# Putting the four sequence positions of a block innermost, and adding the first bias once

## The chip, the cores and the metric

The kernel runs on one core of one Trainium2 chip. The time is device microseconds of one execution; the runs before gave a median of 1297.45 us over three (1296.06 to 1299.17). Everything is float32, and nearly all matrix products are taken as three passes over a "high" and a "low" part of each operand (float32r tiles), so that most tensors are written twice: ScalarE writes the high part (a rounded copy), VectorE the low part (whole minus high).

## The reference, cut to what matters

Input `x` is 128 sequences (batch) of 32 positions of 512 features. Two layers follow each other:

```python
def layer0(x):
    y = conv(x, lengths)                 # along the 512 features, one kernel per position, masked
    base = y @ W_base.T + b_base         # <- the bias b_base of this layer
    gate = softmax(y @ W_gate.T); thr = sigmoid(y @ W_thr + b_thr) / 8
    w = relu(gate - thr); w = w / sum(w)
    moe = 2 * einsum('ner,ne,eor', y @ A_w.T, w, B_w)      # 8 experts of rank 16
    return base + moe

def layer1(x):
    z = x @ base_weight.T + base_bias + lora(x, adapter of this sequence)
    return down(silu(gate(z)) * up(z))   # 512 -> 1792 -> 512, weights scaled by low-rank products

x1  = x + layer0(x)
out = x1 + layer1(x1)
```

`b_base` is therefore part of `x1`, and `x1` is used twice: as input of layer 1 and as the residual that is added at the end.

## The kernel before, in words

**Two stages.** Layer 0 and the scaling of the layer 1 weights run first, to about 306 us; layer 1 then runs in four groups of 32 sequences, some 245 us each.

**Stage one** walks over the 32 positions `s`, in 8 blocks of 4. A position is called a head `h = 4b + j`. Per step TensorE issues, in program order: the convolution of position `s` (12 matmuls into `ps_conv`), the mixture of an earlier output tile (3 into `ps_base`), `lora_and_gates(s-1)` (8 matmuls into `ps_ag`, lines 1380 and 1382), once per block four transposes of the weighted expert vectors (`ps_th`, line 1409), a few matmuls that build scaling tiles for the layer 1 weights (`ps_scale`), and one output tile of the base product (12 into `ps_base`). In `lora_and_gates` the stationary operand, 128 columns that LDWEIGHTS brings in, is a slice of `yt_r`, the convolved and masked input of one position; the moving operand is the small weight `ag_r` of 276 or 138 columns. So each of its 8 matmuls has a weight load of its own.

VectorE issues per step: `u_low(s+1)` (low part of the next position's input), `mask_y(s)`, `make_x1(s-6)` (adds `x` to a finished output tile, line 1051), `y_low(s)`, `add_low_part(s-1)`, once per block the 13 small gate operations, and the scaling of two weight tiles. ScalarE issues `u_high(s+1)`, `y_high(s)` and a copy of half of `ps_ag`. Each engine works strictly in this order; semaphores tie them.

**Around it.** When position 18's weight tiles are scaled and stored (SyncE stores them after `conv(19)`), GpSimd gathers the layer 1 adapters with 32 indirect DMAs into `a_first`; ScalarE and VectorE meet the first of them in step 24. Steps 22 to 31 scale the 14 chunks of the down weight, which pass through four staging slots (load, scale, store, load the next). At the end of the stage the last two blocks of `x1` go from SBUF straight into layer 1's input (`late_high` on ScalarE, line 723; `late_low` on VectorE, line 1133); the earlier ones go through DRAM (`xt_high`, line 719; `xt_low`, line 1127).

**Layouts before.** `xa` (the input) is `[p, slot, k, 4 heads, 128 sequences]` and `yt_r` is `[p, part, k, 4 heads, 128 sequences]`: the 128 values of one head are adjacent. `x1t` and everything in layer 1 orders the 64 tokens of a block and a group half as (head, sequence).

**The bias before.** `b_base` (`bias0`) is not in `x1t`. It is added wherever `x1` is read: in `xt_high` and `late_high` (as the activation's bias), in `xt_low` and `late_low` (as the scalar of a scalar_tensor_tensor), and in `evacuate` (line 1208), the last step of the output.

Of the kernel before, what the change touches and what calls it, by code (L numbers as in the profile page):

```python
# [14 lines left out]
P = 128  # L15
# [13 lines left out]
HB = 4  # L29
# [47 lines left out]
def build(nc, t):  # L77
    ctx = ExitStack()
    with ctx:
# [11 lines left out]
        gu = [place(n, [P, KD, HID], F32, o) for n, o in (("gate_w", 0), ("up_w", 28672))]  # L91
        xa = place("xa", [P, XSLOTS, KD, HB, P], F32, 57344)
        comb = place("comb", [P, 2, 4, 2 * P], F32, 81920)
# [6 lines left out]
        small = place("small", [P, 256], F32, 149824)  # L100
        yt_r = [place(f"yt_r{n}", [P, 2, KD, HB, P], F32R, o) for n, o in ((0, 106496), (1, 150848))]
        ut_r = place("ut_r", [P, 2, 2, DIM], F32R, 167232)
# [223 lines left out]
        def head_of(v, j):  # L326

            return v[:, :, j, :]

        def by_block(v):  # L330

            return v.rearrange("p (k b) -> p k b", b=P)

        def unit_cols(v, u):

            return v.rearrange("p (h b) -> p h b", b=HS)[:, :, 8 * (u % 2):8 * (u % 2 + 1)]

# [33 lines left out]
        def _(sp):  # L371
# [11 lines left out]
            def load_x(b):  # L383
                sp.dma_start(xa[:, b % XSLOTS].rearrange("p j h b -> p (j h b)"), x_t[b]
                             ).then_inc(x_in[b % XSLOTS], 16)
# [135 lines left out]
            for n in range(4):  # L521
                sp.wait_ge(s_dout[n], 16 * (4 if n < 2 else 3))
            sp.wait_ge(xl_split, 2 * KD)
            for g in range(NG):
# [120 lines left out]
        def _(act):  # L645
            def high(out, in_):
                return act.activation(out, in_, ACT.Copy)  # L647
# [28 lines left out]
            def u_high(h):  # L676
                b, j = divmod(h, HB)
                act.wait_ge(x_in[b % XSLOTS], 16 * (b // XSLOTS + 1))
                wait(act, conv_done, h - 1)
                high(by_block(ut_r[:, h % 2, 0]), head_of(xa[:, b % XSLOTS], j)).then_inc(ut_hi, 1)  # L680

            def y_high(h):
                b, j = divmod(h, HB)
                act.wait_ge(ym_done, h + 1)
                wait(act, base_done, KD * (b - 1))
                if h == HB:
                    act.wait_ge(s_wsp, 2)
                high(head_of(yt_r[b % 2][:, 0], j), by_block(ym[:])).then_inc(yt_hi, 1)

# [26 lines left out]
            def xt_high(g, half, k):  # L716
                act.wait_ge(xt_in, 16 * (2 * g + half + 1))
                n = NB if g else NB - 2
                act.activation(xt_r[g % 2][:, 0, half, k, 0:n * HB * HS].rearrange("p (b n) -> p b n", b=n),
                               xt[g % 2][:, 0:n, k, :], ACT.Identity, bias=bias0[:, k:k + 1]).then_inc(xt_hi, 1)  # L720

            def late_high(b, k):
                act.activation(xt_r[0][:, 0, :, k, b * HB * HS:(b + 1) * HB * HS], x1t[:, b % 2, 0:2, k],
                               ACT.Identity, bias=bias0[:, k:k + 1]).then_inc(xl_hi, 1)

# [28 lines left out]
            act.wait_ge(x1_done, HB * (NB - 1))  # L754
            for k in range(KD):
                late_high(NB - 2, k)
            hwt_high(NB - 1)
            for k in range(KD):
                act.wait_ge(x1_done, HB * (NB - 1) + k + 1)
                late_high(NB - 1, k)  # L760

# [130 lines left out]
        def _(dve):  # L892
# [109 lines left out]
            def u_low(h):  # L1002
                dve.wait_ge(ut_hi, h + 1)
                b, j = divmod(h, HB)
                low(by_block(ut_r[:, h % 2, 1]), head_of(xa[:, b % XSLOTS], j), by_block(ut_r[:, h % 2, 0])
                    ).then_inc(ut_done, 1)
# [48 lines left out]

# [74 lines left out]
            def late_low(b, k):  # L1130
                dve.wait_ge(xl_hi, KD * (b - NB + 2) + k + 1)
                part = [xt_r[0][:, i, :, k, b * HB * HS:(b + 1) * HB * HS] for i in range(2)]
                dve.scalar_tensor_tensor(part[1], x1t[:, b % 2, 0:2, k], bias0[:, k:k + 1], part[0].bitcast(F32),
                                         ALU.add, ALU.subtract).then_inc(xl_split, 1)

# [33 lines left out]
            for k in range(KD):  # L1169
                xt_low(0, 1, k)  # L1170
            for k in range(KD):
                late_low(NB - 2, k)
            hwt_low(NB - 1)
# [3 lines left out]
            for k in range(KD):  # L1177
                make_x1(HB * (NB - 1) + k)
                late_low(NB - 1, k)

# [151 lines left out]
        def _(pe):  # L1332
# [52 lines left out]

            def base(n):
                b, o = divmod(n, KD)
                if n == 0:
                    pe.wait_ge(s_wsp, 2)
                if b == NB - 1 and o >= 2:  # L1390
                    pe.wait_ge(s_wmul, 2 * NGU + CH)
                else:
                    wait(pe, x1_done, n - 1)
                split3(base_bank(n)[:], [[base_r[:, part, k, o * P:(o + 1) * P] for part in range(2)] for k in range(KD)],
                       [[yt_r[b % 2][:, part, k].rearrange("p h b -> p (h b)") for part in range(2)]
                        for k in range(KD)],
                       stop=False).then_inc(base_done, 1)
# [57 lines left out]
            def lora_h(g, u):  # L1455
# [27 lines left out]
            def lora_out(g, half, o):  # L1483
                for u in (2 * half, 2 * half + 1):
# [181 lines left out]
```

## Time and profile before

| what | value |
|---|---|
| median of the runs | 1297.45 us |
| the profiled execution | 1297.45 us, of which its span is 1295.6 us |
| TensorE busy | 1216.7 us (94%) |
| VectorE busy | 828.4 us (64%) |
| ScalarE busy | 500.8 us (39%) |
| TensorE on the chain that ended last | 84% |
| VectorE on it | 5% |

The busy shares are averages over both stages. The chain that ended last is followed back from the last instruction, at each step to what released it; an engine's share of it says how much of the span that engine set. In the 40 slices of the page TensorE shows 9 (90% or more) nearly everywhere; the dips are at the start, at about 230 us, and at the change from stage one to stage two.

### The profile page before, as it was taken

Reading aid. Unit: us, or ns where it says so; the run is one execution under the profiler, and the core shown is the slowest. Engines: PE = TensorE matmul, PEld = TensorE weight load, DVE = VectorE, ACT = ScalarE, POOL = GpSimd, SP = SyncE. Lnnn points to the kernel's source line nnn. Section 1 sums busy time; section 2 is a strip of 40 time slices with the busy share of each in tenths; the row PEclk is TensorE's granted clock in tenths of the full one; section 3 lists DMA queues with packets and bytes.
Section 4 is the critical chain, followed back from the end, with each engine's and each line's share of the span. In section 5 each row is a group of like instructions: output and inputs, shape, how many; then the busy total and the mean of one; then the engine's idle time right before and its main releaser. Section 6 shows DMA issues by size and latency. Waiting matters only on the chain.

```text
span 1295.6 us, 15715 instructions
## 1 busy us (share of the span) xinstructions
PE 1216.7 (94%) x5832; PEld 1022.7 (79%) x5832; DVE 828.4 (64%) x1310; ACT 500.8 (39%) x877; POOL 215.5 (17%) x221
## 2 busy tenths in 40 slices
PE   0689999799999999999999999999999999999998
PEld 0578888687878888887888888878888887888886
DVE  8477666465576675637666675476676637667653
ACT  0432222133543345535334453443435525343442
POOL 5034327200300001612000034200000610000000
PEclk9899999899999999999999999999999999999999
DMA  9376777664132325522232544132335621232342
GB/s 300 114 248 215 248 257 233 205 230 170 49 114 82 113 90 195 200 77 74 90 106 91 176 165 151 51 102 94 101 102 180 198 94 45 95 114 90 114 130 82
DMA packets 99341, 180.87 MB, mean 140 GB/s; under 512 B 9281, under 2 KB 59585, under 8 KB 93506
## 3 DMA queue, kind: packets, MB, share of 16 engines
q1 hardware_dynamic: 86498, 164.13, 38.8%
q0 software_dynamic: 5376, 8.40, 2.1%
q10 hardware_dynamic: 7392, 7.34, 1.8%
q8 instruction: 47, 0.77, 0.2%
q14 instruction: 28, 0.23, 0.1%
HBM read 146.39 MB, written 33.46 MB: 139 GB/s over the span
## 4 chain that ended last, share of the span: by engine, by line
PE 84%; DVE 5%; POOL 2%; ACTq 2%; issue 2%; DMA 2%; ACT 1%; SPq 0%; DVEq 0%; POOLq 0%
PE bank_c L1338 20%; PE bank_a L1338 20%; PE bank_d L1338 20%; PE bank_b L1338 14%; PE ps_base L1338 5%; PE ps_conv L1338 3%; POOL a_first L606 2%; ACTq L653 2%; PE ps_ag L1380 1%; DMA down_scratch<-dstage 1%; PE ps_scale L1418 0%; PE ps_scale L1338 0%; DVE w_r L895 0%; DVE x1t L1051 0%; DVE u L1281 0%
## 5 line engine op out<-in xcount | busy, mean ns | idle before, releaser
L895 DVE TENSOR_TENSOR w_r<-raw,w_r 128x512 fp32r<-128x512 f32 x308 | 208.3, 686 | 36.5 <-ACT w_r L647 36.5
L647 ACT ACTIVATE w_r<-raw 128x512 fp32r<-128x512 f32 x308 | 183.8, 621 | 67.3 <-PE bank_b L1338 50.1
L606 POOL DMA_INDIRECT low_raw<-in_lora_a,ia_u x96 | 101.3, 1055 | 605.3 <-DVE at_r L895 510.0
L1338 PE MATMUL bank_c<-z_r,w_r 128*128 128x512 f32 x672 | 161.9, 390 | 6.4 <-DVE u L1281 6.4
L1338 PE MATMUL bank_a<-z_r,w_r 128*128 128x512 f32 x672 | 161.7, 390 | 1.2 <-ACT s L844 1.2
L1338 PE MATMUL bank_d<-z_r,w_r 128*128 128x512 f32 x672 | 161.4, 389 | 0.0
L1338 PEld LDWEIGHTS bank_c<-z_r,w_r 128*128 128x128 f32 x672 | 125.9, 188 | 34.0 <-issue 8.0
L1338 PEld LDWEIGHTS bank_a<-z_r,w_r 128*128 128x128 f32 x672 | 125.8, 188 | 27.5 <-issue 1.6
L1338 PEld LDWEIGHTS bank_d<-z_r,w_r 128*128 128x128 f32 x672 | 126.2, 188 | 26.2
L895 DVE TENSOR_TENSOR act_r<-act,act_r 128x512 fp32r<-128x512 f32 x112 | 77.1, 691 | 86.0 <-ACT act_r L647 85.7
L647 ACT ACTIVATE act_r<-act 128x512 fp32r<-128x512 f32 x112 | 69.9, 628 | 105.4 <-PE bank_b L1338 63.9
L1338 PE MATMUL ps_base<-yt_r,base_r 128*128 128x512 f32 x360 | 90.8, 402 | 13.2 <-DVE x1t L1051 13.2
L1338 PEld LDWEIGHTS ps_base<-yt_r,base_r 128*128 128x128 f32 x360 | 67.1, 192 | 28.5 <-DVE x1t L1051 14.7
L1338 PE MATMUL bank_b<-act_r,w_r 128*128 128x512 f32 x336 | 85.3, 389 | 0.0
L1338 PE MATMUL bank_a<-act_r,w_r 128*128 128x512 f32 x336 | 85.3, 389 | 0.0
L1338 PE MATMUL bank_c<-act_r,w_r 128*128 128x512 f32 x336 | 85.3, 389 | 0.0
L1338 PE MATMUL bank_d<-act_r,w_r 128*128 128x512 f32 x336 | 85.3, 389 | 0.0
L1338 PE MATMUL bank_b<-z_r,w_r 128*128 128x512 f32 x336 | 80.7, 389 | 0.0
L1275 DVE TENSOR_TENSOR u<-s,bank_b 128x1024 f32<-128x1024 f32 x28 | 34.2, 1220 | 61.7 <-PE bank_b L1338 61.7
L1338 PEld LDWEIGHTS bank_b<-z_r,w_r 128*128 128x128 f32 x336 | 63.1, 188 | 13.1
L1338 PEld LDWEIGHTS bank_c<-act_r,w_r 128*128 128x128 f32 x336 | 63.1, 188 | 13.1
L1338 PEld LDWEIGHTS bank_b<-act_r,w_r 128*128 128x128 f32 x336 | 63.1, 188 | 13.1
(228 smaller groups left out, 1717.8 us busy)
## 6 DMA issues: line engine op xcount, KB each, us to landing
raw<-gate_up_scratch SPq DMA_DIRECT2D x28, 1024.0 KB
raw<-gate_up_scratch SPq DMA_DIRECT2D x28, 768.0 KB, 4.3
toep<-kernel_scratch SPq DMA_DIRECT2D x32, 512.0 KB, 4.3
raw<-down_scratch SPq DMA_DIRECT2D x16, 1024.0 KB
raw<-down_scratch SPq DMA_DIRECT2D x16, 768.0 KB, 4.7
xa<-in_x_t SPq DMA_DIRECT2D x8, 1024.0 KB, 7.6
x_scratch<-x1t SPq DMA_DIRECT2D x8, 1024.0 KB, 6.5
res<-x_scratch SPq DMA_DIRECT2D x8, 1024.0 KB, 6.5
```

The costliest lines, as they stand in the source:

```text
L606: pool.indirect_dma_start(dst, None, t["lora_a"], bass.IndirectOffsetOnAxis(ap=ia_u[:, sample:sample + 1], axis=0)).then_inc(a_in, 16)
L647: return act.activation(out, in_, ACT.Copy)
L653: act.dma_start(gu[m][:, :, cols], t[name].rearrange("(k p) i -> p k i", p=P)[:, :, cols]).then_inc(s_big, 16)
L895: return dve.tensor_tensor(out, whole, high_.bitcast(F32), ALU.subtract)
L1275: dve.tensor_tensor(u2[:], s1[:], BB[:], ALU.add).then_inc(u2_made, 1)
L1338: last = pe.matmul(out, wk[a], xk[b], start=start and n == 0, stop=stop and n == total - 1, skip_group_check=more)
L1380: pe.matmul(ps_ag[:, 0:2 * AGW], yt_r[b % 2][:, 0, k, j], ag_r[:, k].rearrange("p s n -> p (s n)"), start=k == 0, stop=False)
```

## The change

The order of tokens is turned round. `xa` and `yt_r` become `[p, ..., k, 128 sequences, 4 heads]`, and all later tensors order tokens as (sequence, head); the host lays out the input and reads the output to match. The 512 values of one head are then four elements (16 bytes) apart, in one long row, instead of four adjacent rows of 128. Where one head is addressed (`head_of`), accesses therefore step by 16 bytes: the read in `u_high` and in `u_low`, the write in `y_high` and in `y_low`, `y_low`'s read of the high part, and the weight loads of `lora_and_gates`. The transposes write `ps_th` with the same step. Whole-block accesses (`base`, `make_x1`, the stores) stay contiguous, and a unit of eight sequences in layer 1 becomes runs of 32 elements where it was runs of 8.

The bias is added once, in `make_x1`, which becomes a scalar_tensor_tensor. The bias goes out of `xt_high`, `xt_low`, `late_high`, `late_low` and `evacuate`, and block 6 of the late part is split by group half (two instructions of 256 elements) instead of by feature tile (four of 128).

The order of VectorE in one step of stage one (positions 6 and up; `yt_r<-ym` is `y_low`, `ut_r<-xa` is `u_low`), before:

```order
L1051 TENSOR_TENSOR x1t<-ps_base,xa 128x4x8x16 [waits mixture_done]
L895 TENSOR_TENSOR yt_r<-ym,yt_r 128x4x128 [waits y_high]
L1059 TENSOR_TENSOR ag_sum<-ag_sum,ps_ag 128x138 [waits lora_and_gates_copied]
L1109 TENSOR_TENSOR gate_w<-gate_w,ps_scale 128x2x256 [waits scale_tile_full] x2
L895 TENSOR_TENSOR ut_r<-xa,ut_r 128x512 [waits u_high]
```

and in the changed kernel:

```order
L1043 SCALAR_TENSOR_TENSOR x1t<-ps_base,bias,xa 128x8x64 [waits mixture_done]
L887 TENSOR_TENSOR yt_r<-ym,yt_r 128x512 [waits y_high]
L1051 TENSOR_TENSOR ag_sum<-ag_sum,ps_ag 128x138 [waits lora_and_gates_copied]
L1101 TENSOR_TENSOR gate_w<-gate_w,ps_scale 128x2x256 [waits scale_tile_full] x2
L887 TENSOR_TENSOR ut_r<-xa,ut_r 128x512 [waits u_high]
```

Nothing has moved; the first row has become another operation, and the forms differ. A step between elements does not show in such a row. TensorE's rows of the stage are the same in both kernels.

VectorE at the end of stage one, from the last blocks of `x1` on (`xt_r<-x1t` is `late_low`), before:

```order
L1051 TENSOR_TENSOR x1t<-ps_base,xa 128x4x8x16 [waits mixture_done]
L1127 SCALAR_TENSOR_TENSOR xt_r<-xt,bias,xt_r 128x384 [waits x1_high] x4
L1133 SCALAR_TENSOR_TENSOR xt_r<-x1t,bias,xt_r 128x2x64 [waits last_x1_high] x4
L895 TENSOR_TENSOR hwt_r<-ps_th,hwt_r 128x512 [waits h_high]
L895 TENSOR_TENSOR proj_r<-proj_raw,proj_r 128x512 [waits proj_high] x4
L1051 TENSOR_TENSOR x1t<-ps_base,xa 128x4x8x16 [waits x1_out1,mixture_done]
L1133 SCALAR_TENSOR_TENSOR xt_r<-x1t,bias,xt_r 128x2x64 [waits last_x1_high]
```

and in the changed kernel:

```order
L1043 SCALAR_TENSOR_TENSOR x1t<-ps_base,bias,xa 128x8x64 [waits mixture_done]
L887 TENSOR_TENSOR xt_r<-xt,xt_r 128x384 [waits x1_high] x4
L887 TENSOR_TENSOR xt_r<-x1t,xt_r 128x4x64 [waits last_x1_high] x2
L887 TENSOR_TENSOR hwt_r<-ps_th,hwt_r 128x512 [waits h_high]
L887 TENSOR_TENSOR proj_r<-proj_raw,proj_r 128x512 [waits proj_high] x4
L1043 SCALAR_TENSOR_TENSOR x1t<-ps_base,bias,xa 128x8x64 [waits x1_out1,mixture_done]
L887 TENSOR_TENSOR xt_r<-x1t,xt_r 128x2x64 [waits last_x1_high]
```

Two of the four instructions on block 6 are gone, and all of them are plain subtractions now; the last pair stands four times in both.

The diff, cut to its core:

```diff
-        xa = place("xa", [P, XSLOTS, KD, HB, P], F32, 57344)
+        xa = place("xa", [P, XSLOTS, KD, P, HB], F32, 57344)
-        yt_r = [place(f"yt_r{n}", [P, 2, KD, HB, P], F32R, o) for n, o in ((0, 106496), (1, 150848))]
+        yt_r = [place(f"yt_r{n}", [P, 2, KD, P, HB], F32R, o) for n, o in ((0, 106496), (1, 150848))]
         def head_of(v, j):
-            return v[:, :, j, :]
-        def by_block(v):
-            return v.rearrange("p (k b) -> p k b", b=P)
+            return v[:, :, :, j].rearrange("p k b -> p (k b)")
         def unit_cols(v, u):
-            return v.rearrange("p (h b) -> p h b", b=HS)[:, :, 8 * (u % 2):8 * (u % 2 + 1)]
+            return v.rearrange("p (n b h) -> p n (b h)", b=HS, h=HB)[:, :, 8 * HB * (u % 2):8 * HB * (u % 2 + 1)]
...
-                high(by_block(ut_r[:, h % 2, 0]), head_of(xa[:, b % XSLOTS], j)).then_inc(ut_hi, 1)
+                high(ut_r[:, h % 2, 0], head_of(xa[:, b % XSLOTS], j)).then_inc(ut_hi, 1)
-                high(head_of(yt_r[b % 2][:, 0], j), by_block(ym[:])).then_inc(yt_hi, 1)
+                high(head_of(yt_r[b % 2][:, 0], j), ym[:]).then_inc(yt_hi, 1)
...
-                act.activation(xt_r[g % 2][:, 0, half, k, 0:n * HB * HS].rearrange("p (b n) -> p b n", b=n),
-                               xt[g % 2][:, 0:n, k, :], ACT.Identity, bias=bias0[:, k:k + 1]).then_inc(xt_hi, 1)
+                high(xt_r[g % 2][:, 0, half, k, 0:n * HB * HS].rearrange("p (b n) -> p b n", b=n),
+                     xt[g % 2][:, 0:n, k, :]).then_inc(xt_hi, 1)
...
-            for k in range(KD):
-                late_high(NB - 2, k)
+            for half in range(2):
+                high(xt_r[0][:, 0, half, :, 384:448], x1t[:, 0, half]).then_inc(xl_hi, 1)
...
-                low(head_of(yt_r[b % 2][:, 1], j), by_block(ym[:]), head_of(yt_r[b % 2][:, 0], j)).then_inc(yt_done, 1)
+                low(head_of(yt_r[b % 2][:, 1], j), ym[:], head_of(yt_r[b % 2][:, 0], j)).then_inc(yt_done, 1)
...
-                dve.tensor_tensor(x1t[:, b % 2, :, o].rearrange("p g (h b) -> p h g b", b=HS),
-                                  base_bank(n)[:].rearrange("p (h g b) -> p h g b", h=HB, b=HS),
-                                  xa[:, b % XSLOTS, o].rearrange("p h (g b) -> p h g b", b=HS), ALU.add
-                                  ).then_inc(x1_done, 1)
+                dve.scalar_tensor_tensor(
+                    x1t[:, b % 2, :, o], base_bank(n)[:].rearrange("p (g n) -> p g n", g=8), bias0[:, o:o + 1],
+                    xa[:, b % XSLOTS, o].rearrange("p (g b) h -> p g (b h)", g=8), ALU.add, ALU.add
+                    ).then_inc(x1_done, 1)
...
-                dve.scalar_tensor_tensor(part[1], xt[g % 2][:, 0:n, k, :], bias0[:, k:k + 1], part[0].bitcast(F32),
-                                         ALU.add, ALU.subtract).then_inc(xt_split, 1)
+                low(part[1], xt[g % 2][:, 0:n, k, :], part[0]).then_inc(xt_split, 1)
...
-                dve.scalar_tensor_tensor(res[:, :, o], OUT_BANK[half][o].rearrange("p (b n) -> p b n", b=NB),
-                                         bias0[:, o:o + 1], res[:, :, o], ALU.add, ALU.add).then_inc(out_made, 1)
+                dve.tensor_tensor(res[:, :, o], OUT_BANK[half][o].rearrange("p (b n) -> p b n", b=NB), res[:, :, o],
+                                  ALU.add).then_inc(out_made, 1)
...
-                    pe.matmul(ps_ag[:, 0:2 * AGW], yt_r[b % 2][:, 0, k, j], ag_r[:, k].rearrange("p s n -> p (s n)"),
+                    pe.matmul(ps_ag[:, 0:2 * AGW], yt_r[b % 2][:, 0, k, :, j], ag_r[:, k].rearrange("p s n -> p (s n)"),
                               start=k == 0, stop=False)
-                    last = pe.matmul(ps_ag[:, 0:AGW], yt_r[b % 2][:, 1, k, j], ag_r[:, k, 0], start=False,
+                    last = pe.matmul(ps_ag[:, 0:AGW], yt_r[b % 2][:, 1, k, :, j], ag_r[:, k, 0], start=False,
                                      stop=k == KD - 1)
...
-                    last = pe.transpose(ps_th[:, j * P:(j + 1) * P], hw[:, j, :], ident[:])
+                    last = pe.transpose(ps_th[:].rearrange("p (b h) -> p b h", h=HB)[:, :, j], hw[:, j, :], ident[:])
```

## Rows read from the trace of the kernel before

**Rows 1.** Busy time by stretch: start:end, length, busy us, granted clock, DMA.

```profile
76.00:77.00 1.00, 1.00 (x6) 1.00 (x6) 0.54 (x1) 0.00 (x0) 0.92 (x2) 0.50 0.00 0
80.00:188.00 108.00, 105.57 (x608) 93.36 (x608) 77.61 (x162) 26.56 (x60) 42.67 (x52) 1.00 0.76 242
```

**Rows 2.** Chain of waits, one step of stage one: start us, us, what.

```profile
120.06 0.13 PE ps_ag L1380
...
120.90 0.07 PE ps_ag L1382
120.97 0.44 PE ps_th L1409 x4
...
121.88 2.76 PE ps_base L1338 x12
```

**Rows 3.** Timeline, weight loads of ps_ag: start us, us, engine, line, operation, tile.

```profile
76.33 0.33 PEld L1382 LDWEIGHTS ps_ag<-ag_r,yt_r 128*128 128x128 f32 x1
76.56 0.33 PEld L1380 LDWEIGHTS ps_ag<-ag_r,yt_r 128*128 128x128 f32 x1
...
120.27 0.19 PEld L1380 LDWEIGHTS ps_ag<-ag_r,yt_r 128*128 128x128 f32 x1
120.38 0.19 PEld L1382 LDWEIGHTS ps_ag<-ag_r,yt_r 128*128 128x128 f32 x1
```

**Rows 4.** Groups by line, 43 to 44.2 us: busy us, mean ns | idle before.

```profile
L969 DVE SCALAR_TENSOR_TENSOR cw<-em,trig 128x32 f32<-128x32 f32 x1 | 0.2, 222 | 10.1 <-ACT trig L665 10.1
L970 DVE SCALAR_TENSOR_TENSOR cw<-trig 128x32 f32<-128x32 f32 x1 | 0.2, 215 | 0.0
L971 DVE SCALAR_TENSOR_TENSOR cw<-em,cw 128x32 f32<-128x32 f32 x1 | 0.2, 193 | 0.0
```

**Rows 5.** Groups by line and shape, whole span, TensorE.

```profile
L1338 PE MATMUL bank_c<-xt_r,at_r 128*128 128x256 f32 x96 | 12.0, 281 | 0.0
...
L1338 PE MATMUL bank_c<-hm_r,bg_r 128*128 128x256 f32 x48 | 6.4, 283 | 0.0
```

**Rows 6.** Groups by line and shape, whole span, VectorE and ScalarE.

```profile
L895 DVE TENSOR_TENSOR ut_r<-xa,ut_r 128x512 fp32r<-128x512 f32 x32 | 23.3, 728 | 11.9 <-ACT ut_r L647 11.9
...
L1051 DVE TENSOR_TENSOR x1t<-ps_base,xa 128x512 f32<-128x512 f32 x30 | 20.6, 688 | 3.5 <-PE ps_base L1338 2.5
...
L1208 DVE SCALAR_TENSOR_TENSOR res<-bank_d,bias,res 128x512 f32<-128x512 f32 x8 | 5.6, 745 | 0.0
```

**Rows 7.** Chain of waits, from the gather to the last blocks.

```profile
187.73 0.36 SPq L411
...
240.82 4.79 PE ps_base L1338 x12
...
249.65 2.76 PE ps_base L1338 x12
...
261.49 0.69 DVE x1t L1051
...
268.56 0.64 ACT yt_r L647
...
271.95 9.42 DMA down_scratch<-dstage
...
286.65 2.12 DVE xt_r L1127 x4
```

**Rows 8.** Timeline, VectorE and TensorE: idle before and its releaser in brackets.

```profile
120.60 0.68 DVE L1051 TENSOR_TENSOR x1t<-ps_base,xa 128x512 f32<-128x512 f32 x1
...
126.53 0.69 DVE L1037 TENSOR_TENSOR ym<-ps_conv,mask 128x512 f32<-128x512 f32 x1 [1.86 <-PE ps_conv L1338]
...
240.82 4.79 PE L1338 MATMUL ps_base<-yt_r,base_r 128*128 128x512 f32 x12 [8.75 <-DVE x1t L1051]
...
287.72 0.28 ACT L694 ACTIVATE ag_sum<-ps_ag 128x138 f32<-128x138 f32 x1 [2.11 <-PE ps_ag L1382]
...
305.81 0.40 ACT L723 ACTIVATE xt_r<-x1t,bias 128x128 fp32r<-128x128 f32 x1 [1.02 <-DVE x1t L1051]
```

More of the change, by code:

```diff
@@ L383, in load_x @@
             def load_x(b):
-                sp.dma_start(xa[:, b % XSLOTS].rearrange("p j h b -> p (j h b)"), x_t[b]
+                sp.dma_start(xa[:, b % XSLOTS].rearrange("p j b h -> p (j b h)"), x_t[b]
                              ).then_inc(x_in[b % XSLOTS], 16)
@@ L522, in _ @@
                 sp.wait_ge(s_dout[n], 16 * (4 if n < 2 else 3))
-            sp.wait_ge(xl_split, 2 * KD)
+            sp.wait_ge(xl_split, 6)
             for g in range(NG):
@@ L718, in xt_high @@
                 n = NB if g else NB - 2
-                act.activation(xt_r[g % 2][:, 0, half, k, 0:n * HB * HS].rearrange("p (b n) -> p b n", b=n),
-                               xt[g % 2][:, 0:n, k, :], ACT.Identity, bias=bias0[:, k:k + 1]).then_inc(xt_hi, 1)
-            def late_high(b, k):
-                act.activation(xt_r[0][:, 0, :, k, b * HB * HS:(b + 1) * HB * HS], x1t[:, b % 2, 0:2, k],
-                               ACT.Identity, bias=bias0[:, k:k + 1]).then_inc(xl_hi, 1)
+                high(xt_r[g % 2][:, 0, half, k, 0:n * HB * HS].rearrange("p (b n) -> p b n", b=n),
+                     xt[g % 2][:, 0:n, k, :]).then_inc(xt_hi, 1)
             u_high(0)
@@ L759, in _ @@
                 act.wait_ge(x1_done, HB * (NB - 1) + k + 1)
-                late_high(NB - 1, k)
+                high(xt_r[0][:, 0, :, k, 448:512], x1t[:, 1, 0:2, k]).then_inc(xl_hi, 1)
             def w_high(q):
@@ L1004, in u_low @@
                 b, j = divmod(h, HB)
-                low(by_block(ut_r[:, h % 2, 1]), head_of(xa[:, b % XSLOTS], j), by_block(ut_r[:, h % 2, 0])
+                low(ut_r[:, h % 2, 1], head_of(xa[:, b % XSLOTS], j), ut_r[:, h % 2, 0]
                     ).then_inc(ut_done, 1)
@@ L1126, in xt_low @@
                 part = [xt_r[g % 2][:, i, half, k, 0:n * HB * HS].rearrange("p (b n) -> p b n", b=n) for i in range(2)]
-                dve.scalar_tensor_tensor(part[1], xt[g % 2][:, 0:n, k, :], bias0[:, k:k + 1], part[0].bitcast(F32),
-                                         ALU.add, ALU.subtract).then_inc(xt_split, 1)
[L1130 to L1134, printed above, removed]
+                low(part[1], xt[g % 2][:, 0:n, k, :], part[0]).then_inc(xt_split, 1)
             for s in range(SEQ):
@@ L1170, in _ @@
                 xt_low(0, 1, k)
-            for k in range(KD):
-                late_low(NB - 2, k)
+            for half in range(2):
+                dve.wait_ge(xl_hi, half + 1)
+                low(xt_r[0][:, 1, half, :, 384:448], x1t[:, 0, half], xt_r[0][:, 0, half, :, 384:448]
+                    ).then_inc(xl_split, 1)
             hwt_low(NB - 1)
@@ L1178, in _ @@
                 make_x1(HB * (NB - 1) + k)
-                late_low(NB - 1, k)
+                dve.wait_ge(xl_hi, 3 + k)
+                low(xt_r[0][:, 1, :, k, 448:512], x1t[:, 1, 0:2, k], xt_r[0][:, 0, :, k, 448:512]
+                    ).then_inc(xl_split, 1)
             def w_low(q):
@@ L1394, in base @@
                 split3(base_bank(n)[:], [[base_r[:, part, k, o * P:(o + 1) * P] for part in range(2)] for k in range(KD)],
-                       [[yt_r[b % 2][:, part, k].rearrange("p h b -> p (h b)") for part in range(2)]
+                       [[yt_r[b % 2][:, part, k].rearrange("p b h -> p (b h)") for part in range(2)]
                         for k in range(KD)],
@@ L1466, in lora_h @@
                     if g == 0 and u == 0:
-                        pe.wait_ge(xl_split, KD + k + 1)
+                        pe.wait_ge(xl_split, 3 + k)
                     last = split3(unit_h_bank(u), [[at_r[g % 2][:, u, part, k] for part in range(2)]],
@@ L1488, in lora_out @@
                                   [[bg_r[:, u % 2, part, o * P:(o + 1) * P] for part in range(2)]],
-                                  [[hm_r[:, u % 2, part].rearrange("p (h b) -> p h b", b=8) for part in range(2)]],
+                                  [[hm_r[:, u % 2, part].rearrange("p (n b) -> p n b", n=NB) for part in range(2)]],
                                   start=False, stop=u % 2 == 1)
@@ L1622 @@
     p = np.arange(P)
-    token = np.arange(UT) % 8
+    token = np.arange(UT) // HB % 8
     data = {
@@ L1651 @@
         "rank_rows": con(np.stack([p % RANK1, p], axis=1).astype(f)),
-        "x_t": con(a["x"].transpose(1, 2, 0)[:, back].reshape(NB, HB, KD, P, BATCH).transpose(0, 3, 2, 1, 4)
+        "x_t": con(a["x"].transpose(1, 2, 0)[:, back].reshape(NB, HB, KD, P, BATCH).transpose(0, 3, 2, 4, 1)
                    ).reshape(NB, P, KD * HB * BATCH),
@@ L1663 @@
     r = run_bass_kernel_spmd(nc, [arrays], core_ids=[0])
-    o = r.results[0]["out_x"].reshape(NG, 2, P, NB, KD, HB, HS)[:, :, ::-1]
-    return np.ascontiguousarray(o.transpose(0, 1, 6, 3, 5, 4, 2)).reshape(BATCH, SEQ, DIM)
+    o = r.results[0]["out_x"].reshape(NG, 2, P, NB, KD, HS, HB)[:, :, ::-1]
+    return np.ascontiguousarray(o.transpose(0, 1, 5, 3, 6, 4, 2)).reshape(BATCH, SEQ, DIM)
```

## The prediction, made before the changed kernel was run

> **What bounds the kernel now.** I read the page's busy times first, then the busy time by stretch, then the chain of waits piece by piece through stage one, then the groups by line and shape. Between 80 and 188 us TensorE is busy 105.57 of 108 us at full granted clock, VectorE 77.61 [rows 1]. Whatever lengthens TensorE's step there lengthens the stretch. At 187.73 SyncE stores the last scaled tiles, which lets GpSimd gather [rows 7]; the gather is not touched, so its end follows conv(19) at a fixed distance. TensorE sits idle 8.75 us before its first work after the gather, at 240.82 [rows 8]. From there it is TensorE's until VectorE's x1t at 261.49, then VectorE's with a ScalarE link at 268.56, then a store and a load of the down chunks (271.95), then VectorE's again from 286.65 [rows 7], and TensorE's to the end.
>
> Inside one step the reader is to see the eight matmuls of lora_and_gates, from 120.06 to 120.97: 0.91 us [rows 2]. Their columns are few (276 and 138); what paces them is the weight load: loads start 0.11 us apart (120.27, 120.38), and 0.23 apart (76.33, 76.56) where the granted clock was 0.50, which is 1.2 GHz of 2.4 [rows 1, 3]. A longer load is therefore paid in full, eight times a step.
>
> **The change part by part.**
>
> *What a step of 16 bytes costs.* No row shows it as such. The nearest are three VectorE operations of 32 elements: L969 reads one operand with a step of 66 elements and takes 222 ns, L970 reads both so and takes 215, L971 reads contiguously and takes 193 [rows 4]. That is 0.69 to 0.91 ns more per element; I take 0.8. On 512 elements: 0.35 to 0.46 us, taken 0.40 for u_low. y_low has two such streams, 0.35 to 0.92, taken 0.50, near one stream, since L970 with two costs no more than L969. For ScalarE's u_high and y_high no row bears on it: 0 to 0.46, taken 0.40.
>
> *The weight load.* Lower bound zero: the interval follows TensorE's own clock [rows 3], so the memory may have room left, and a moving operand that is read in runs of eight with gaps (281 ns) costs no more than a contiguous one (283) [rows 5]. But those runs are 32 bytes; here each column is alone. Upper bound: VectorE's 0.91 ns on 128 columns, 0.117 us a load. I take 128 x 0.8 = 0.10 us, so 0.80 us a step, as both engines read the same memory and the row with a lone element is nearer than the one with runs.
>
> The Trainium skill (SBUF — State Buffer, Specifications) has 16-byte cachelines, at least two hits per line for full bandwidth, and a penalty for each cross to a new line. Four float32 fill a line, so by it every column of these loads pays and the sum is mine; by the rows on the runs of eight alone it would be the first rival's. Of a weight load no run here shows it yet.
>
> *The sum*, along the chain:
> 1. lora_and_gates(1) to (17) run before conv(19) ends; the first one lies beside other waiting. 17 x 0.80 = 13.6 us (0 to 17 x 0.93 = 15.8).
> 2. Four groups of transposes lie in that stretch. Their writes now step by 16 bytes in PSUM. Layer 1 already writes runs of eight with gaps at 283 ns [rows 5], which speaks for nothing; the upper bound is 4 x 128 x 0.91 ns = 0.47 a group. Taken 0.1 each: 0.4 us.
> 3. VectorE in that stretch gains 0.40 + 0.50 + 0.06 us a step, the last since make_x1 goes from the 688 ns form to the 745 ns form [rows 6]. It idled 1.86 us before mask_y in the step of 126.53 [rows 8], and TensorE's step is 0.8 longer: hidden. In the step after the gates it is nearest to showing: x1 is ready at 120.60 + 0.68 = 121.28, base starts at 121.88 [rows 2, 8], 0.60 us spare. VectorE comes 1.4 us later there (y_high 0.43, y_low 0.50, u_low 0.40, make_x1 0.06), TensorE 1.6 (two groups): hidden.
> 4. In steps 19 to 24 six groups, 4.8 us, fall into the idle 8.75: nothing.
> 5. After the gather one u_low and one make_x1 stand on the chain: 0.46 us. TensorE's first base tile there takes 4.79 us where a later one takes 2.76 [rows 7]; with half of the idle time gone the clock might not fall, which would give back 2.0. Taken as 0.
> 6. Two groups on TensorE up to 261.49: 1.6 us.
> 7. VectorE from 261.49 to 271.95: y_low waits for a y_high that is 0.40 longer, of which 0.35 shows (make_x1 covers the rest), y_low 0.50, u_low 0.40, y_high at 268.56 0.40, y_low 0.50: 2.15 us.
> 8. The store and load to 286 stay. Then xt_low loses its bias, four times 0.06: -0.23; make_x1 twice +0.12; and the low part of ps_ag's last group comes 0.35 late, half of a range from 0 to 0.7, as its copy at 287.72 is at the end of a TensorE run now some 1.9 us longer [rows 8]: +0.24 in all.
> 9. Last transposes 0.1. The last four tiles run serially, ScalarE waiting for each x1t (1.02 us) [rows 8]: make_x1 +0.06, late_low -0.06, late_high taken at -0.06 (the bias operand's price on ScalarE is in no row above): -0.25. The last evacuate -0.06 [rows 6]. Together -0.21.
>
> Layer 1 itself has no other change on its chain: xt_high and xt_low of the next group run beside the down products, and runs of 32 replace runs of 8 where the latter cost nothing [rows 5].
>
> 13.6 + 0.4 + 0.46 + 1.6 + 2.15 + 0.24 - 0.21 = 18.2 us. The profiled execution took 1297.45 us, 1295.6 of span and 1.85 around it, and is the median itself: 1315.7 us. With all lower prices (0.69 ns, ScalarE and transposes free) the sum is about 14, with all upper ones 24: 1311.5 to 1321.5.
>
> **The rivals.**
>
> *The weight load hides the step; the vector engines do not.* For it: the interval tied to TensorE's clock. Against it: 0.11 us a load is 0.86 ns per column, less than the 1.7 to 1.9 ns a lone element takes on VectorE ((688 - 193) / 480 = 1.03 contiguous [rows 4, 6], plus 0.69 to 0.91). Then terms 1 and 6 go, and item 3 shows: 1.4 late against 0.60 spare, 0.8 us in each of three steps after the gates, and about 1.0 in the first, where the transposes wait for hw. 3.4 + 0.46 + 2.15 - 0.23 + 0.12 - 0.31 = 5.6: 1303 us.
>
> *A step of four elements is as good as none.* VectorE's rows have a step of 264 bytes, and 16 may stay within what one access fetches. This one is not slower: what is left is xt_low -0.23, the late tiles -0.25, the end -0.06 and make_x1 four times +0.06 on the chain, -0.3 us: 1297.1 us. It decides if a strided 512-element operation stays under 0.75 us and the load interval at 0.11. It would be faster than -2.6 us only with the 2.0 of item 5 beside it. That is also the case in which the layout costs nothing and only the bias counts.
>
> *A short step costs twice a long one.* Should neighbouring lines be slower one after the other than distant ones, the load gains 0.2 us instead of 0.1 and everything above doubles: 36 us, 1333.5. No row has a short step, so none speaks against it; the 0.69 of L970 with two far streams speaks for a flat price.
>
> The Trainium skill (Vector Engine (DVE) Microarchitecture Reference, Measured stream behaviour on trn2) gives 1.73 ns per element for one source that hops 4 KiB and 2.50 for a step of 24 words, against 1.054 contiguous. The long hop's 0.68 is what L970 shows; the short step's 1.45 would make the sum some 33 us, between my forecast and this rival. No row here has such a step.
>
> **How the numbers follow.** Forecast 0.56, loads hidden 0.25, nothing costs 0.11, double 0.08. The range 1299.5 to 1326 takes in the forecast's own 1311.5 to 1321.5 and the first rival, and leaves out most of the other two. About 0.2%, 2.6 us, is what a measurement of this kernel can tell. Slower by more: 0.56 + 0.08 + 0.20 of the first rival, 0.84. Within: 0.08 of "nothing costs" and 0.04 of the first rival (VectorE's slack larger than I read), 0.12. Faster: 0.04, "nothing costs" with the clock kept up and a little from the first rival.
>
> **What would show it.** Weight loads of ps_ag at 0.21 us apart instead of 0.11, and the group 1.7 us instead of 0.91; u_low near 1.09 and y_low near 1.2 us, y_high near 1.03; make_x1 near 0.745, xt_low and evacuate near 0.69; conv(19) some 14 us later, TensorE's idle time before the first base after the gather near 4 us instead of 8.75, and no new wait of TensorE for VectorE before. Layer 1's stretches unchanged. The prediction is wrong if the loads stay at 0.11, or if TensorE waits for VectorE in every step.

## The result and the profile after

The changed kernel takes 1317.13 us (median of four runs, 1315.14 to 1320.39) against 1297.14 of the kernel before on the same chip (1296.06 to 1299.17): a ratio of 1.0154, 95% interval 1.0131 to 1.0179, about 20.0 us slower. The profiled execution took 1317.83 us, with a span of 1316.0, which is 20.4 more than before's. Times given as places lie on the span of their own run, those of an experiment on the experiment's.

The page of the changed kernel, busy times and the chain by engine:

```profile
PE 1242.5 (94%) x5832; PEld 1050.7 (80%) x5832; DVE 849.5 (65%) x1308; ACT 528.4 (40%) x875; POOL 219.7 (17%) x221
...
PE 86%; DVE 5%; POOL 2%; ACTq 2%; ACT 2%; issue 2%; DMA 1%; SPq 0%; POOLq 0%; DVEq 0%
```

TensorE's share of the span is what it was, and it holds 86% of the chain where it held 84; its busy time grew by 25.8 us (1216.7 before).

The timeline of the changed kernel, three neighbouring weight loads (PEld) of ps_ag at full granted clock (start us, us, engine, line, operation, tile):

```profile
119.56 0.33 PEld L1369 LDWEIGHTS ps_ag<-ag_r,yt_r 128*128 128x128 f32 x1
...
119.79 0.33 PEld L1371 LDWEIGHTS ps_ag<-ag_r,yt_r 128*128 128x128 f32 x1
...
120.03 0.33 PEld L1369 LDWEIGHTS ps_ag<-ag_r,yt_r 128*128 128x128 f32 x1
```

They start 0.235 us apart, where they started 0.118 apart in the mean of such a group (the pair in [rows 3] is 0.11 apart), and last 0.33 instead of 0.19.

The groups by line and shape of the changed kernel (busy us, mean ns of one, then idle before):

```profile
L1043 DVE SCALAR_TENSOR_TENSOR x1t<-ps_base,bias,xa 128x512 f32<-128x512 f32 x30 | 22.5, 748 | 3.8 <-PE ps_base L1327 2.7
...
L643 ACT ACTIVATE ut_r<-xa 128x512 fp32r<-128x512 f32 x32 | 35.7, 1119 | 4.6 <-DMA xa<-in_x_t 4.6
L887 DVE TENSOR_TENSOR ut_r<-xa,ut_r 128x512 fp32r<-128x512 f32 x32 | 34.4, 1075 | 5.7 <-ACT ut_r L643 5.6
L643 ACT ACTIVATE yt_r<-ym 128x512 fp32r<-128x512 f32 x32 | 36.4, 1137 | 127.7 <-DVE ym L1029 127.7
L887 DVE TENSOR_TENSOR yt_r<-ym,yt_r 128x512 fp32r<-128x512 f32 x32 | 35.8, 1120 | 18.6 <-ACT yt_r L643 18.6
L1398 PE MATMUL ps_th<-ident,hw 128*128 128x128 f32 x32 | 5.0, 278 | 0.0
...
L1197 DVE TENSOR_TENSOR res<-bank_d,res 128x512 f32<-128x512 f32 x8 | 5.2, 682 | 0.0
```

u_low went from 728 to 1075 ns, make_x1 from 688 to 748, the evacuation from 745 to 682 [rows 6]. ScalarE's two operations are at 1.12 and 1.14 us; y_high took 0.64 before [rows 7].

The chain of the changed kernel from the stores to the last blocks (start us, us, what):

```profile
202.16 0.36 SPq L407
...
249.61 2.86 DMA a_first<-in_lora_a,ia_u
...
253.03 1.11 ACT ut_r L643
...
256.54 5.49 PE ps_base L1327 x12
...
309.36 0.18 PE ps_ag L1371
...
309.88 0.31 DVE ag_sum L1051
...
314.62 3.03 PE ps_base L1327 x12
```

and the same last base tile on the chain of the kernel before:

```profile
293.96 3.04 PE ps_base L1338 x12
```

Against [rows 7]: SyncE's store comes at 202.16 instead of 187.73 (+14.43), the base tile after the gather at 256.54 instead of 240.82 (1.29 more). The row to see is what is missing. From 256.54 to the last ps_ag matmul at 309.36 the chain is TensorE's alone: base, convolution, mixture, lora_and_gates, step after step. Before, it went there through x1t, y_high and the down chunks' store. The base tile at 314.62 stood at 293.96 before, so this part grew by 20.66 - 15.72 = 4.94 us. The end is 0.26 us shorter: 14.43 + 1.29 + 4.94 - 0.26 = 20.4.

### The profile page after: what moved, and what is told of

Its sections match the earlier page's. It is cut to its first block, busy times and chain, and to the rows that moved or that the text cites. A ratio compares the mean times of both kernels' runs of the same rounds, so it can differ in the third digit from the quotient of the medians.

```text
span 1316.0 us, 15711 instructions
## 1 busy us (share of the span) xinstructions
PE 1242.5 (94%) x5832; PEld 1050.7 (80%) x5832; DVE 849.5 (65%) x1308; ACT 528.4 (40%) x875; POOL 219.7 (17%) x221
## 4 chain that ended last, share of the span: by engine, by line
PE 86%; DVE 5%; POOL 2%; ACTq 2%; ACT 2%; issue 2%; DMA 1%; SPq 0%; POOLq 0%; DVEq 0%
PE bank_c L1327 20%; PE bank_a L1327 19%; PE bank_d L1327 19%; PE bank_b L1327 13%; PE ps_base L1327 6%; PE ps_conv L1327 3%; POOL a_first L602 2%; ACTq L649 2%; PE ps_ag L1369 2%; PE ps_ag L1371 1%; DVE w_r L887 0%; DVE z_r L887 0%; PE ps_scale L1407 0%; PE ps_scale L1327 0%; DVE u L1270 0%
## 5 line engine op out<-in xcount | busy, mean ns | idle before, releaser
L643 ACT ACTIVATE yt_r<-ym 128x512 fp32r<-128x512 f32 x32 | 36.4, 1137 | 127.7 <-DVE ym L1029 127.7
L887 DVE TENSOR_TENSOR z_r<-z,z_r 128x512 fp32r<-128x512 f32 x48 | 31.8, 690 | 66.2 <-ACT z_r L643 65.4
L1327 PEld LDWEIGHTS bank_a<-act_r,w_r 128*128 128x128 f32 x336 | 63.1, 188 | 13.1
```

The source lines that it names most:

```text
L887: return dve.tensor_tensor(out, whole, high_.bitcast(F32), ALU.subtract)
L1327: last = pe.matmul(out, wk[a], xk[b], start=start and n == 0, stop=stop and n == total - 1, skip_group_check=more)
```

## The experiments

**1. The price of a step, by itself.** In the kernel before, the loads of lora_and_gates read tiles that are there anyway, with another step in each block (1, 2, 3, 4, 6, 8, 12, 16 elements); the reads of u_high and u_low go round the steps 1 to 4.

```diff
...
+            n = b % 4 + 1
+            v = xa[:, b % XSLOTS].rearrange("p k h b -> p (k h b)")[:, 0:DIM * n]
+            return v.rearrange("p (c n) -> p c n", n=n)[:, :, 0]
...
+                n = (1, 2, 3, 4, 6, 8, 12, 16)[b]
...
-                    pe.matmul(ps_ag[:, 0:2 * AGW], yt_r[b % 2][:, 0, k, j], ag_r[:, k].rearrange("p s n -> p (s n)"),
+                    pe.matmul(ps_ag[:, 0:2 * AGW], src[0], ag_r[:, k].rearrange("p s n -> p (s n)"),
...
```

> The kernel before with other operands, for the time of single instructions alone: block b of four positions loads the weights of lora_and_gates with a step of 1, 2, 3, 4, 6, 8, 12, 16 elements (from moeb_r in the first block, else from base_r), and u_high and u_low read the first elements of their input slot with a step of 1, 2, 3, 4 elements, twice through; gates and convolution inputs are not the reference's. Theory (a lone element per 16-byte line pays a flat extra): loads 0.117 us apart at 1 and 2, between at 3, 0.235 at 4 and the same at 6, 8, 12, 16; u_low 0.68 us at 1 and 2, near 0.97 at 3, 1.08 at 4; u_high 0.62, 0.62, near 1.0, 1.12. Rival (any element that is not adjacent pays): 0.235 already at 2, and 1.08 for u_low at 2. Second rival (short steps are dearer than long ones): the interval falls from 4 to 16.

Timeline of this kernel (one execution, 1307.36 us): loads at step 2 (91.81), 3 (128.17), 4 (149.78) and 16 (293.58), and u_high and u_low at step 1 (71.75), 3 (108.48) and 4 (136.85):

```profile
71.75 0.62 ACT L653 ACTIVATE ut_r<-xa 128x512 fp32r<-128x512 f32 x1
73.72 0.69 DVE L901 TENSOR_TENSOR ut_r<-xa,ut_r 128x512 fp32r<-128x512 f32 x1
...
91.81 0.20 PEld L1390 LDWEIGHTS ps_ag<-ag_r,base_r 128*128 128x128 f32 x1
91.94 0.19 PEld L1388 LDWEIGHTS ps_ag<-ag_r,base_r 128*128 128x128 f32 x1
...
108.48 0.90 ACT L653 ACTIVATE ut_r<-xa 128x512 fp32r<-128x512 f32 x1
110.03 0.83 DVE L901 TENSOR_TENSOR ut_r<-xa,ut_r 128x512 fp32r<-128x512 f32 x1
...
128.17 0.26 PEld L1388 LDWEIGHTS ps_ag<-ag_r,base_r 128*128 128x128 f32 x1
128.34 0.26 PEld L1390 LDWEIGHTS ps_ag<-ag_r,base_r 128*128 128x128 f32 x1
...
136.85 1.12 ACT L653 ACTIVATE ut_r<-xa 128x512 fp32r<-128x512 f32 x1
138.40 1.07 DVE L901 TENSOR_TENSOR ut_r<-xa,ut_r 128x512 fp32r<-128x512 f32 x1
...
149.78 0.33 PEld L1388 LDWEIGHTS ps_ag<-ag_r,base_r 128*128 128x128 f32 x1
150.01 0.33 PEld L1390 LDWEIGHTS ps_ag<-ag_r,base_r 128*128 128x128 f32 x1
...
293.58 0.32 PEld L1388 LDWEIGHTS ps_ag<-ag_r,base_r 128*128 128x128 f32 x1
293.80 0.31 PEld L1390 LDWEIGHTS ps_ag<-ag_r,base_r 128*128 128x128 f32 x1
```

A load starts every 0.12 us at steps 1 and 2, every 0.172 at 3, 0.23 at 4 and 0.22 to 0.265 from 6 to 16. The price rises up to step 4, where each float32 stands in 16 bytes of its own, and stays near that. u_low takes 0.69 us at step 2 as at step 1, u_high 0.66 where it takes 0.62 at step 1; both take less at step 3 than the 0.97 and 1.0 that were expected. One number fits: 128 columns at step 4 touch 128 such 16-byte pieces, 0.235 / 128 = 1.84 ns each (0.235 from the changed kernel); at step 3 they touch 96, 0.172 / 96 = 1.79; at step 2, 64, which would be 0.118, no more than the load takes anyway. The vector engines follow it with a constant on top: 384 and 512 pieces at 1.84 ns are 0.71 and 0.94 us, and u_low takes 0.83 and 1.07 (0.12 and 0.13 more), u_high 0.90 and 1.12 (0.19 and 0.18 more). That is a fit to these steps; what happens inside a load no run shows. The Trainium skill (SBUF — State Buffer, Specifications) has this picture: 16-byte lines, two hits in each wanted for full bandwidth, a penalty for each new one. The free step 2 and the nearly flat price from 4 on agree with it. The 2.50 ns that the Trainium skill (Vector Engine (DVE) Microarchitecture Reference, Measured stream behaviour on trn2) has for a step of 24 words, on both sources or on the destination alone, isn't the price of a step of four: VectorE took 1.07 us for 512 elements in u_low, 2.1 ns each, and 1.12 in y_low, which writes with the step too, 2.2 ns each.

**2. Loads with step 2 in the kernel before**, timed; they read the weights moeb_r instead of the position's values.

```diff
-                    pe.matmul(ps_ag[:, 0:2 * AGW], yt_r[b % 2][:, 0, k, j], ag_r[:, k].rearrange("p s n -> p (s n)"),
+                    pe.matmul(ps_ag[:, 0:2 * AGW], moeb_r[:, 0, 0:2 * P].rearrange("p (c h) -> p c h", h=2)[:, :, k % 2],
+                              ag_r[:, k].rearrange("p s n -> p (s n)"),
...
```

> The kernel before, but lora_and_gates loads columns of moeb_r with a step of two elements (8 bytes); gate logits and expert products are not the reference's. Theory (two elements per line keep up with the columns): loads 0.117 us apart, the time of the kernel before within 2 us. Rival (any step costs): some 15 us more, as with a step of four.

1296.54 us (1295.04 to 1299.3), ratio 1.0005 (0.9995 to 1.0016). Step 2 costs nothing that the time shows, and reading another tile doesn't either, so the next two runs measure the step alone.

**3. Loads with step 4 in the kernel before, nothing else.**

```diff
-                    pe.matmul(ps_ag[:, 0:2 * AGW], yt_r[b % 2][:, 0, k, j], ag_r[:, k].rearrange("p s n -> p (s n)"),
+                    pe.matmul(ps_ag[:, 0:2 * AGW], moeb_r[:, 0, :].rearrange("p (c h) -> p c h", h=HB)[:, :, k],
+                              ag_r[:, k].rearrange("p s n -> p (s n)"),
...
```

> The kernel before, but lora_and_gates takes its stationary operand from moeb_r with a step of four elements (16 bytes); the gate logits and expert products are not those of the reference. Only TensorE's loads are strided; everything else is the old layout. Theory: loads 0.235 us apart, the group 1.70 us, 13 steps of 0.79 us each up to conv(19) plus 1 to 2 us from the first steps, 1 to 3 us after the gather: 14 us above the kernel before (11.5 to 16), 1311 us. Rival (the vector operations set the pace): within 2 us of the kernel before. If the two parts add up, this excess and that of the run with plain loads make some 23 us; if one hides the other, clearly more than the 20 of the changed kernel.

1312.99 us (1312.23 to 1314.01), ratio 1.0122 (1.0104 to 1.0139): 15.4 us. Its chain:

```profile
199.19 0.36 SPq L411
...
252.44 5.29 PE ps_base L1338 x12
...
310.20 3.04 PE ps_base L1338 x12
```

The store is 11.5 us late, the base after the gather 11.6. From there to the last base it is 57.76 us against 53.14 in the kernel before, again on TensorE alone up to the last ps_ag: the loads by themselves turn the chain there.

**4. The changed kernel with adjacent loads** (again from moeb_r): all of the change but the loads.

```diff
-                    pe.matmul(ps_ag[:, 0:2 * AGW], yt_r[b % 2][:, 0, k, :, j], ag_r[:, k].rearrange("p s n -> p (s n)"),
+                    pe.matmul(ps_ag[:, 0:2 * AGW], moeb_r[:, 0, k * P:(k + 1) * P], ag_r[:, k].rearrange("p s n -> p (s n)"),
...
```

> The changed kernel, but lora_and_gates takes its stationary operand from 128 adjacent columns of the expert weights moeb_r, not from yt_r; count, shape and order of the matmuls stay, the gate logits and expert products are not those of the reference. Only TensorE's strided loads are gone; VectorE and ScalarE still read and write with the step of 16 bytes. Theory (TensorE's loads set most of the cost): loads 0.117 us apart again, the group of eight 0.91 us; what is left is the start of the stage, some 4 us up to conv(5), where VectorE and ScalarE set the pace, 0.4 us of new wait in each step after the gates, 1.3 us after the gather and some 2 us at the end of the stage: 9 us above the kernel before (6 to 11), 1306 us. Rival (the longer vector operations set the pace and the loads only fill time in which TensorE would wait): as slow as the changed kernel, 1317 us, with new waits of TensorE for VectorE of 10 us or more.

1306.18 us (1305.7 to 1307.69), ratio 1.0074 (1.0057 to 1.0092): 8.5 us. Its chain:

```profile
193.70 0.36 SPq L407
...
247.80 5.41 PE ps_base L1327 x12
...
281.77 8.32 DMA down_scratch<-dstage
...
302.51 3.02 PE ps_base L1327 x12
```

The down chunks are on the chain again. The store is 6.0 us late without a single slow load. So the two halves, 15.4 and 8.5, make 23.9 where the whole change costs 20.0: some 4 us of either lie under the other.

**5. The layout without the bias.** The bias back in its five places, make_x1 a plain addition.

```diff
-                dve.scalar_tensor_tensor(
-                    x1t[:, b % 2, :, o], base_bank(n)[:].rearrange("p (g n) -> p g n", g=8), bias0[:, o:o + 1],
-                    xa[:, b % XSLOTS, o].rearrange("p (g b) h -> p g (b h)", g=8), ALU.add, ALU.add
+                dve.tensor_tensor(
+                    x1t[:, b % 2, :, o], base_bank(n)[:].rearrange("p (g n) -> p g n", g=8),
+                    xa[:, b % XSLOTS, o].rearrange("p (g b) h -> p g (b h)", g=8), ALU.add
...
```

> The changed kernel with the bias put back to its five old places; only the layout is changed. Theory (the layout is the whole cost, the bias on the chain is worth some 0.3 us): the changed kernel's time plus 0.3 us, between 0 and 1, so near 1317.4 us, ratio to the kernel before 1.0156. Rival (adding the bias once gives back several us that the layout then costs on top): 3 us or more above the changed kernel, 1320 us or later.

1317.89 us (1315.63 to 1318.95), ratio 1.0155 (1.0138 to 1.0172), where the whole change has 1.0154. What moving the bias is worth is less than these intervals, some 2 us either way, can tell.

**6. Only u_high and u_low with step 4, and 7. only y_high and y_low**, both in the kernel before. In 6 the reads mix the positions, in 7 the writes do, and there the loads are the adjacent ones of moeb_r.

```diff
+        def stepped(v, j):
+            return v.rearrange("p k h b -> p (k h b)").rearrange("p (c n) -> p c n", n=HB)[:, :, j]
...
-                high(by_block(ut_r[:, h % 2, 0]), head_of(xa[:, b % XSLOTS], j)).then_inc(ut_hi, 1)
+                high(ut_r[:, h % 2, 0], stepped(xa[:, b % XSLOTS], j)).then_inc(ut_hi, 1)
...
```

> The kernel before, but u_high and u_low read their input slot with a step of four elements; nothing else is strided, and the convolution gets the same slot's values in another order. Splits the 8.5 us that were left with plain loads. Theory (these two instructions have a step of slack, but stand on the chain in the first steps and once after the gather): u_high 1.12 us and u_low 1.07, 2 to 4 us above the kernel before, 1300.5 us. Rival (the time with plain loads came from the input side, which conv waits for): 6 us or more.

```diff
-                high(head_of(yt_r[b % 2][:, 0], j), by_block(ym[:])).then_inc(yt_hi, 1)
+                high(stepped(yt_r[b % 2][:, 0], j), ym[:]).then_inc(yt_hi, 1)
...
```

> The kernel before, but y_high writes, and y_low reads and writes, yt_r with a step of four elements, and lora_and_gates loads plain columns of moeb_r, so that no load is strided; the products get their tokens in another order. The other half of the split. Theory (mask, y_high, y_low and the gates stand in one line behind each convolution, and twice on the chain before the down chunks are scaled): y_high 1.14 us and y_low 1.10, TensorE waiting for x1t after the gates, 4 to 6 us above the kernel before, 1302.5 us; the sum with the input side is 7 to 10. Rival (hidden in VectorE's idle time): within 2 us.

Experiment 6: 1300.18 us (1299.53 to 1302.53), ratio 1.0034 (1.002 to 1.0048), 3.5 us. Experiment 7: 1300.55 (1298.52 to 1304.65), ratio 1.0031 (1.002 to 1.0041), 3.9 us, just under what was expected. Together 7.4 of the 8.5 of experiment 4; the other 1.1 us was not taken apart. In experiment 6 the store is not late (187.84). From the chain of experiment 7:

```profile
190.11 0.36 SPq L415
...
264.02 1.14 ACT yt_r L651
...
276.30 7.92 DMA down_scratch<-dstage
```

The store is 2.4 us late, and y_high's 1.14 us stands on the chain ahead of the down chunks.

**8. The slow loads under long matmuls.** In the changed kernel, from position 6 on, each ps_ag matmul stands behind one of the wide matmuls of conv or mixture, so that its load has another matmul to lie under.

```diff
...
             for s in range(SEQ):
+                if s >= 6:
+                    loads_between(s - 1)
                 conv(s)
                 if s >= 6:
                     mixture(s - 6)
-                if s >= 1:
+                elif s >= 1:
                     lora_and_gates(s - 1)
...
```

> The changed kernel with the same matmuls in another order: from step 6 on, one matmul of lora_and_gates follows each of the six widest matmuls of the convolution and the first two of the mixture, so that each strided load can lie under a matmul of 384 or 512 columns. Theory (a load costs only what no wide matmul covers): a wide matmul and a narrow one together take 0.235 + 0.117 = 0.35 us, so the 23 matmuls of convolution, mixture and gates take some 3.7 us instead of 4.3; 14 such steps before the gather and a few after it, less new waits for x1t where the convolution now ends 0.7 us later: 3 to 11 us below the changed kernel, 1310 us. Rival (a load isn't covered, whatever stands before it): no gain, 1317 us or later.

1320.29 us (1319.06 to 1321.98), ratio 1.018 (1.0163 to 1.0197): not 1310, and no faster than the changed kernel, whose interval (1.0131 to 1.0179) overlaps this one. One step on its timeline, and what TensorE waited for (us in total, times, longest):

```profile
137.37 0.75 DVE L1043 SCALAR_TENSOR_TENSOR x1t<-ps_base,bias,xa 128x512 f32<-128x512 f32 x1 [0.31 <-PE ps_base L1329]
138.17 3.04 PE L1329 MATMUL ps_base<-yt_r,base_r 128*128 128x512 f32 x12 [0.38 <-DVE x1t L1043]
```

```profile
PE ps_base L1329 <- DVE x1t L1043: 21.8, 24, 8.1
```

The loads did hide: convolution, mixture and ps_ag take 3.8 us on the chain (133.56 to 137.34), in the changed kernel 4.3 (132.03 to 136.35). But the mixture now ends last of the three, make_x1 starts when it ends, and base(next) wants the bank that make_x1 reads. The step is 138.17 - 130.60 = 7.57 us, as in the changed kernel (129.27 to 136.86, 7.59). In the changed kernel the 1.7 us of ps_ag lay between mixture and base and covered make_x1. The cover went with the cost.

**9. The mixture ahead of the convolution**, in the kernel of experiment 8, and make_x1 ahead of mask_y on VectorE, so that make_x1 is covered again.

```diff
-                mask_y(s)
                 if s >= 6:
                     make_x1(s - 6)
+                mask_y(s)
...
-                conv(s)
                 if s >= 6:
                     mixture(s - 6)
+                conv(s)
```

> The kernel with the loads between wide matmuls, and one more move: each step's mixture goes ahead of the convolution on TensorE, and make_x1 ahead of mask_y on VectorE, so that base has its x1t before the convolution ends. Theory (hiding the loads did save 0.53 us a step, and the wait of base for x1t, 24 times and 13.7 us without the one after the gather, took it back): that wait nearly gone, 7 us before the gather and up to 3 after it: some 10 us below the changed kernel, 1307 us (1304 to 1312). Rival (VectorE's longer operations are the bound once the loads are hidden): TensorE waits elsewhere, for ut_r, hw or yt_r, and the time stays above 1314 us.

1320.83 us (1320.59 to 1322.5), ratio 1.0187 (1.0162 to 1.0212): missed too. An ordinary step did get shorter, 7.14 us (base at 136.42 and 143.56). The step with the gates did not. Its chain:

```profile
119.86 1.14 ACT yt_r L643
...
121.02 1.63 DVE yt_r L887
...
126.45 1.09 DVE ut_r L887
127.55 0.66 DVE x1t L1043
...
130.00 1.11 DVE yt_r L887
```

Here VectorE and ScalarE are the bound: y_high, y_low, the gates, u_low, make_x1 and the next mask one after the other, TensorE behind them. Four steps take 30.49 us (base at 136.42 and 166.91), in the changed kernel 30.34 (136.86 and 167.20), in the kernel before 27.21 (128.67 and 155.88). So with the loads hidden, the strided operations of the vector engines hold the block at nearly the same length. That reading comes from the chain; a kernel with both cured, which would show it, was not run.

**10. The same order in the kernel before**, to see if it is worth something there.

> The kernel before with the mixture ahead of the convolution and make_x1 ahead of mask_y; no strided access and no other change. Theory (in the old layout base hardly waits for x1t, 13.2 us of which 8.75 are the gather's): 0 to 3 us below the kernel before, 1296 us. Rival (make_x1 ahead delays mask_y, y_high and y_low where these are on the chain): 1 to 3 us above.

1296.12 us (1292.1 to 1298.42), ratio 0.9989 (0.9975 to 1.0003): no difference that can be told. No kernel here beats the kernel before.

## Why the prediction came out as it did, by its steps

*Price of the step.* Taken 0.8 ns per element, from VectorE's three small operations [rows 4]. Those step by 66 elements; that a step of four costs about as much no row showed then, so this fit is in part luck. Experiment 1's loads cost nearly the same from step 4 to 16. Loads: 0.10 us taken, 0.12 measured. Group of eight: 0.80 more taken; on the chain 119.50 to 121.20 is 1.70 us against 0.91, 0.79 more, as the group's first load lies under the mixture. A load dearer than taken and one load in eight hidden cancel. u_low 1.09 taken, 1.075 measured; y_low 1.2 and 1.12; y_high 1.03 and 1.14. The upper bound for ScalarE, 0.46, was too low: it paid 0.50.

*Item 1 and 3, up to the store.* 14.0 forecast, 14.43 measured, but not 17 times 0.80. Item 3, VectorE hidden, fails in the first steps. The chain of the kernel before there, and of the changed kernel:

```profile
82.15 0.60 DVE ut_r L895
...
84.05 1.24 DVE yt_r L895
```

```profile
84.69 0.99 DVE ut_r L887
...
85.73 3.78 PE ps_conv L1327 x12
```

It was VectorE's and ScalarE's before the change, so their longer operations went onto it at once: the convolution of position 3 is still level (78.22 against 78.25), that of position 4 starts at 85.73 instead of 82.81, and takes 3.78 us instead of 2.13, with the granted clock at 0.50 there, 1.2 GHz of 2.4. The kernel before had its slow convolution at position 2 (3.16 us at 73.27, clock 0.50 in [rows 1]); the changed kernel's takes 2.02 there, at 73.70. The busy time of that stretch in the changed kernel (start:end, length, engines, then granted clock and DMA) shows it:

```profile
85.50:89.50 4.00, 3.81 (x14) 3.48 (x14) 2.78 (x6) 2.30 (x3) 3.63 (x4) 0.50 0.69 213
```

Position 5 is 4.7 us late, position 6 4.3. From there to the store the other 10.1 us come in 13 groups of ps_ag matmuls, 0.78 each: item 1's mechanism. Experiments 3 and 4 take it apart, 11.5 us by the loads alone and 6.0 without them; that makes 17.5, so some 3 us of the one lie under the other in the changed kernel.

*Item 2*, transposes 0.1 us a group: 278 ns each against 275, four in 0.46 us against 0.44. That is 0.02 us at most, four times: a write with a step of 16 bytes in PSUM was all but free. The Trainium skill (PSUM — Partial Sum Buffer, Specifications) expects any non-contiguous access there to slow matmuls significantly; these transposes, 278 ns against 275, don't bear it out.

*Items 4 and 5, around the gather.* TensorE's waits there, a first one in the kernel before, and the one in the changed kernel:

```profile
218.21 3.00 PE L1338 MATMUL ps_base<-yt_r,base_r 128*128 128x512 f32 x12 [1.95 <-DVE x1t L1051]
```

```profile
256.54 5.49 PE L1327 MATMUL ps_base<-yt_r,base_r 128*128 128x512 f32 x12 [6.95 <-DVE x1t L1043]
```

Idle time took the six groups, as item 4 said, but not as it said: before, TensorE also waited 1.95 us at 218.21, which is gone, and the base now comes 1.29 late, so the 8.75 became 6.95 and not near 4. Item 5 had 0.46 and measured 1.29. u_high, 1.11 us, stands on the chain at 253.03, which the step did not count (experiment 6, whose store is not late, has that row at 238.88 and its base tile 1.5 us late), and the last gather transfers end 14.9 us later, 0.45 more than the store. The clock was low all the same (base 5.49 us).

*Items 6 to 8* failed as a mechanism. They kept before's chain: two groups on TensorE, then 2.15 us of VectorE, then the down chunks, 3.99 us in all. Measured 4.94, because TensorE's own steps up to the last ps_ag, seven groups of 0.79 or 5.5 us more, overtook that path, and the chain never leaves TensorE. Of the 4.94, 0.70 is the first base tile, 5.49 us against 4.79; it takes 5.49 in the traces of experiments 2 and 10 too, which are as fast as the kernel before, so that part can't be put down to the change. Item 8 met the overtaking only as a margin of 0 to 0.7 us at the last ps_ag copy. Where the loads are left fast, as in experiment 4, before's path is the chain and grows by 54.71 - 53.14 = 1.57 us (0.62 of it that base tile, 5.41 us), not by 2.15 + 0.24.

*Item 9*: -0.21 forecast, -0.26 measured.

The sum, 18.2 us against 20.4 between the profiled spans (1315.7 us against a median of 1317.13), is near because its largest term was sized right, and in part by luck: of the 2.2 it missed, 0.8 lie around the gather, 0.95 on the path that items 6 to 8 had wrong, and 0.4 ahead of the store, where the early steps cost 1.1 more than their four groups and the other groups and transposes 0.7 less than taken. The rivals: "loads hidden" and "as good as none" fell at the first timeline rows (0.235 us) and u_low's 1.075; "a short step costs twice a long one" at the sweep, whose loads cost nearly the same from step 4 to 16.

## What to carry to other kernels

A layout that makes one access contiguous makes another step; count the bytes of the step and ask which engine pays on the chain. Step 2 of float32 was all but free here and step 4 the full price, on weight loads as on ScalarE and VectorE. Before a slow load is hidden under other work, see what the time it took was covering: here it was make_x1, and behind that the vector engines, whose operations had slowed by the same step.

## What the runs showed of the hardware that was not expected

- One price, about 1.84 ns for each new 16 bytes, fits three engines at steps 3 and 4: 0.235 us for 128 columns of a weight load, and, with 0.13 and 0.18 us on top, 1.07 us for 512 elements on VectorE and 1.12 on ScalarE.
- Two strided streams on VectorE (y_low, 1.12 us) cost little more than one (u_low, 1.075).
- Steps of 6 to 16 elements differ a little without an order: 0.223, 0.238, 0.265 and 0.22 us a load at 6, 8, 12 and 16. What makes the difference stays open.
